# Seven block products for each 512 by 512 layer of the two mlp stages, on pairs of chunks

**Profile.** One profiled execution on the slowest core, in us unless ns is written; L12 is line 12 of the kernel. 1 busy time (PEld: TensorE's weight loads), 2 busy tenths in 40 slices (PEclk: granted clock), 3 DMA queues, 4 the chain that ended last, 5 costly groups with the idle time before them and its releaser, 6 DMA issues. The chain is left out here.

```text
span 1897.7 us, 24895 instructions
## 1 busy us (share of the span) xinstructions
PE 1647.4 (87%) x8741; PEld 879.9 (46%) x8789; DVE 940.0 (50%) x2172; ACT 796.4 (42%) x1280; POOL 308.0 (16%) x443
## 2 busy tenths in 40 slices
PE   6578895899997897899889998999679985989998
PEld 2325563344443465444444444666423333554665
DVE  6764338878783233411351004445833446864444
ACT  5253233466665332322132215222488865754221
POOL 1105131322322412100210004000100100023000
PEclk9698897799998899999989999999889997989999
DMA  4623105201000301000000002645231104304553
GB/s 103 251 62 152 44 23 142 82 27 52 27 27 32 139 29 41 0 1 0 0 1 0 0 0 67 137 111 118 51 91 32 32 2 111 105 30 99 116 121 89
DMA packets 56070, 120.92 MB, mean 64 GB/s; under 512 B 8423, under 2 KB 34695, under 8 KB 51155
## 3 DMA queue, kind: packets, MB, share of 16 engines
q1 hardware_dynamic: 53484, 114.34, 22.3%
q0 software_dynamic: 2432, 5.00, 0.8%
q10 hardware_dynamic: 39, 0.07, 0.0%
HBM read 86.17 MB, written 19.96 MB: 56 GB/s over the span
## 5 line engine op out<-in xcount | busy, mean ns | idle before, releaser
L1054 PE MATMUL psum<-f_h,w 128*128 128x512 f32 (+1 forms) x512 | 223.4, 594 | 8.7 <-ACT f_h L1025 6.2
L1872 DVE TENSOR_REDUCE a_most<-psum 128x1 f32<-128x512 f32 (+3 forms) x304 | 181.8, 655 | 30.9 <-PE psum L1718 20.2
L1830 ACT ACTIVATE a_probs<-psum 128x512 f32<-128x512 f32 (+1 forms) x304 | 155.4, 578 | 94.8 <-PE psum L1748 62.4
L2703 ACT ACTIVATE t_silu<-psum 128x512 f32<-128x512 f32 x136 | 81.2, 597 | 242.3 <-PE psum L2761 241.3
L2778 PEld LDWEIGHTS psum<-t_slot,t_hid 128*128 128x128 f32 x1024 | 132.6, 192 | 57.8 <-issue 49.9
L1054 PEld LDWEIGHTS psum<-f_h,w 128*128 128x128 f32 x512 | 96.0, 190 | 131.7 <-issue 118.9
L2131 ACT ACTIVATE ga_probs<-psum 128x1024 f32<-128x1024 f32 (+2 forms) x160 | 138.5, 951 | 24.1 <-PE psum L2045 23.7
L2874 DVE TENSOR_TENSOR t_prod<-t_silu,psum 128x512 f32<-128x512 f32 x104 | 71.6, 688 | 140.2 <-ACT t_silu L2703 140.2
L2778 PE MATMUL psum<-t_slot,t_hid 128*128 128x128 f32 x1024 | 135.0, 277 | 4.7 <-DVE t_hid L2865 4.7
L2761 PE MATMUL psum<-xnT,t_slot 128*128 128x512 f32 x256 | 132.1, 598 | 3.1 <-ACT t_silu L2703 3.1
L2766 PE MATMUL psum<-xnT,t_slot 128*128 128x512 f32 x256 | 131.0, 593 | 0.0
(11 more groups left out here) (402 smaller groups left out, 2736.9 us busy)
## 6 DMA issues: line engine op xcount, KB each, us to landing
t_spread<-factors SPq DMA_DIRECT2D x64, 512.0 KB, 6.4
m_experts<-experts_dram SPq DMA_DIRECT2D x14, 768.0 KB, 9.6
c_halves<-xnT SPq DMA_DIRECT2D x48, 128.0 KB, 2.3
t_slot<-experts_dram SPq DMA_DIRECT2D x32, 192.0 KB, 5.4
a_qs<-scratch_q SPq DMA_DIRECT2D x16, 288.0 KB
a_ks<-scratch_k SPq DMA_DIRECT2D x24, 192.0 KB
ga_qs<-scratch_q SPq DMA_DIRECT2D x16, 288.0 KB
la_qs<-scratch_q SPq DMA_DIRECT2D x16, 288.0 KB
```

Of the source, the lines that this page charges most:

```text
L1054: ins = pe.matmul(core.psum[:, HID[n % 2], :], w(name, i * HT + j), src, start=(i == 0), stop=(i == HT - 1))
L1830: act.activation(probs[:, (n * BLOCKS + b) % PROBS, h0:h0 + heads, 0:wide], src, ACT.Exp, scale=SCALE).then_inc(probs_ready, 1)
L1872: v.tensor_reduce(most[:, row, h0:h0 + heads, qt % KPH], src, AX.X, ALU.max).then_inc(max_read, 1)
```

**Timings so far.**

| What | Value |
|---|---|
| time, median of 3 runs | 1901.63 us (1895.53 to 1905.97) |
| span of the profiled execution | 1897.7 us |
| TensorE (PE) busy | 1647.4 us, 87% of the span |
| VectorE (DVE) busy | 940.0 us, 50% |
| ScalarE (ACT) busy | 796.4 us, 42% |
| GpSimd (POOL) busy | 308.0 us, 16% |
| hidden layers of both mlp stages, L1054, PE | 223.4 us busy, 8.7 us idle before |
| their output, L1060, PE | 30.7 us busy, 6.8 us idle before |
| gelu, L1025, ACT | 44.0 us busy, 206.4 us idle before |

**Reference program.**

```python
def _L2_ffn_ref(x, w1_w, w1_s, w2_w, w2_s, h1_w, h1_s, h2_w, h2_s, w3_w, w3_s):
    D_IN, D_HID = (128, 512)
    def _tlin(x, w, s):
        return jnp.einsum('bsi,oi->bso', x, w) * s
    h = jax.nn.silu(_tlin(x, w1_w, w1_s)) * _tlin(x, w2_w, w2_s)
    h = jax.nn.gelu(_tlin(h, h1_w, h1_s), approximate=False)
    h = jax.nn.gelu(_tlin(h, h2_w, h2_s), approximate=False)
    return _tlin(h, w3_w, w3_s)
...
    x = x + 0.5 * _L2_ffn_ref(_layernorm(x, axis=-1), ...)
    x = x + _L2_attn_ref(_layernorm(x, axis=-1), ...)
    x = x + 0.5 * _L2_ffn_ref(_layernorm(x, axis=-1), ...)
```

**Patch.** A 512 by 512 layer on two chunks is seen as a 2 by 2 block matrix (blocks of 256 by 256) times a 2 by 2 block matrix of activations (256 features by one chunk), and made with seven block products in place of eight. The sums of weight blocks (`joint`) are made by GpSimd at the start of the stage, those of activation blocks (`apart`) by VectorE. Partial sums in PSUM bank A are copied out by ScalarE (`kept`) while TensorE adds further products to the bank; VectorE adds the copies to banks B and C, and ScalarE takes the gelu. The chunk pairs (0, 1) and (3, 2) take turns: layer h1 of each, then layer h2 of each, four units in all. The outputs of chunks 0 and 1 stand behind the second product of the last unit, those of chunks 2 and 3 at the end of the stage. The loops over chunks are written out.

```diff
@@ -972,35 +972,89 @@
 
     nc = core.nc
     HT = 4
+    HALF = HT // 2
+    PAIRS = ((0, 1), (3, 2))
+    UNITS = 2 * len(PAIRS)
+    P1, P2, P6, P7, P5, P3, P4 = PRODUCTS = range(7)
+    S1, S2, S3, S4 = range(4)
+    T1, T2, T3, T4 = range(4)
+    C11, C22, C21 = range(3)
 
     def w(name, j=0):
         a, n = L2_COLS[name]
         return w2[:, a + j * P:a + (j + 1) * P] if n > HT else w2[:, a + j:a + j + 1]
+
+    def blocks_of(name):
+        a, n = L2_COLS[name]
+        whole = w2[:, a:a + n].rearrange("p (i o) -> p i o", o=HT * P)
+        return [[whole[:, HALF * i:HALF * (i + 1), HALF * P * o:HALF * P * (o + 1)] for i in range(2)] for o in range(2)]
 
     with ExitStack() as ctx:
         ln = LayerNorm(core, ctx, tag, ahead=ahead)
         gate = core.sb(ctx, tag + "gate", [P, 2, CH])
         h0 = core.sb(ctx, tag + "h0", [P, HT, N])
-        h1 = core.sb(ctx, tag + "h1", [P, HT, CH])
-        h2 = core.sb(ctx, tag + "h2", [P, HT, CH])
+        aside = core.sb(ctx, tag + "aside", [P, HT, 2 * CH])
+        joint = core.sb(ctx, tag + "joint", [P, 2, 4, HALF, HALF * P])
+        apart = core.sb(ctx, tag + "apart", [P, 4, HALF, CH])
+        kept = core.sb(ctx, tag + "kept", [P, 2, HALF, CH])
         y = core.sb(ctx, tag + "y", [P, TPC, D])
         gate_pe = core.sem(ctx, tag + "gate_pe")
         up_pe = core.sem(ctx, tag + "up_pe")
         silu_ready = core.sem(ctx, tag + "silu_ready")
         h0_ready = core.sem(ctx, tag + "h0_ready")
-        hid_pe = core.sem(ctx, tag + "hid_pe")
+        joint_ready = core.sem(ctx, tag + "joint_ready")
+        apart_ready = core.sem(ctx, tag + "apart_ready")
+        product_pe = core.sem(ctx, tag + "product_pe")
+        kept_ready = core.sem(ctx, tag + "kept_ready")
+        summed = core.sem(ctx, tag + "summed")
         gelu_ready = core.sem(ctx, tag + "gelu_ready")
         y_pe = core.sem(ctx, tag + "y_pe")
         scaled = core.sem(ctx, tag + "scaled")
         added = core.sem(ctx, tag + "added")
         following = norms(ctx)
         block = core.block(ctx)
-        GATE, UP, HID, Y = (0, 1), (2, 3), (0, 1), 4
-        GELUS = 2 * HT
+        GATE, UP, Y = (0, 1), (2, 3), (6, 7)
+        BANK_A, BANK_B, BANK_C = 0, 2, 4
+
+        def columns_of(u, side):
+            return slice(PAIRS[u % 2][side] * CH, (PAIRS[u % 2][side] + 1) * CH)
+
+        def source(u, i, side):
+            if u < 2:
+                return h0[:, i, columns_of(u, side)]
+            return aside[:, i, side * CH:(side + 1) * CH] if u == 2 else h0[:, i, side * CH:(side + 1) * CH]
+
+        def result(u, i, side):
+            if u in (0, 3):
+                return aside[:, i, side * CH:(side + 1) * CH]
+            at = (side if u == 1 else 2 + side) * CH
+            return h0[:, i, at:at + CH]
+
+        def multiplied(u, p, j):
+            return 2 * (len(PRODUCTS) * u + p) + j + 1
+
+        def copied(u, which, j):
+            return 6 * u + 2 * which + j + 1
+
+        def sum_of(u, which, j):
+            return 6 * u + 2 * which + j + 1
+
+        def parted(u, t, k):
+            return 8 * u + 2 * t + k + 1
 
         @block.gpsimd
         def _(g):
             ln.pool(g)
+            g.wait_ge(w2_in, 16)
+            for layer, name in enumerate(("h1T", "h2T")):
+                (a11, a12), (a21, a22) = blocks_of(name)
+                s1, s2, s3, s4 = (joint[:, layer, m, :, :] for m in range(4))
+                g.tensor_tensor(s1, a21, a22, ALU.add).then_inc(joint_ready, 1)
+                g.tensor_tensor(s3, a11, a21, ALU.subtract).then_inc(joint_ready, 1)
+                g.wait_ge(joint_ready, 4 * layer + 1)
+                g.tensor_tensor(s2, s1, a11, ALU.subtract).then_inc(joint_ready, 1)
+                g.wait_ge(joint_ready, 4 * layer + 3)
+                g.tensor_tensor(s4, a12, s2, ALU.subtract).then_inc(joint_ready, 1)
             for c in range(NC - 1):
                 for norm in following:
                     norm.pool(g, c)
@@ -1016,13 +1070,35 @@
                         act.wait_ge(h0_ready, n - 1)
                     act.wait_ge(gate_pe, n + 1)
                     act.activation(gate[:, n % 2, :], core.psum[:, GATE[n % 2], :], ACT.Silu, scale=w("s1", j)).then_inc(silu_ready, 1)
-            act.sem_inc(gelu_ready, 1)
-            with act.Fori(0, NC) as c:
-                for layer, dst, scale in ((0, h1, "sh1"), (1, h2, "sh2")):
-                    for j in range(HT):
-                        n = layer * HT + j
-                        act.wait_ge(hid_pe, c * GELUS + n + 1)
-                        act.activation(dst[:, j, :], core.psum[:, HID[n % 2], :], ACT.Gelu, scale=w(scale, j)).then_inc(gelu_ready, 1)
+
+            def keep(u, p, which, read_by):
+                for j in range(HALF):
+                    act.wait_ge(product_pe, multiplied(u, p, j))
+                    if u and read_by is not None:
+                        act.wait_ge(summed, sum_of(u - 1, read_by, j))
+                    dst = kept[:, which, j, :] if which < 2 else result(u, HALF + j, 1)
+                    act.activation(dst, core.psum[:, BANK_A + j, :], ACT.Copy).then_inc(kept_ready, 1)
+
+            def gelu(u, row, side, which=None):
+                scale = ("sh1", "sh2")[u // 2]
+                for j in range(HALF):
+                    dst = result(u, HALF * row + j, side)
+                    if which is None:
+                        act.wait_ge(product_pe, multiplied(u, P3, j))
+                        src = core.psum[:, BANK_A + j, :]
+                    else:
+                        act.wait_ge(summed, sum_of(u, which, j))
+                        src = dst
+                    act.activation(dst, src, ACT.Gelu, scale=w(scale, HALF * row + j)).then_inc(gelu_ready, 1)
+
+            for u in range(UNITS):
+                keep(u, P1, 0, C11)
+                gelu(u, 0, 0, C11)
+                keep(u, P6, 1, C21)
+                keep(u, P5, 2, None)
+                gelu(u, 1, 1, C22)
+                gelu(u, 0, 1)
+                gelu(u, 1, 0, C21)
 
         @block.tensor
         def _(pe):
@@ -1041,29 +1117,82 @@
                     if n >= 2:
                         pe.wait_ge(h0_ready, n - 1)
                     pe.matmul(core.psum[:, UP[n % 2], :], w("w2T", j), xc, start=True, stop=True).then_inc(up_pe, 1)
-            pe.wait_ge(h0_ready, NC * HT)
-            with pe.Fori(0, NC) as c:
-                for layer, name in ((0, "h1T"), (1, "h2T")):
-                    for j in range(HT):
-                        n = layer * HT + j
-                        pe.wait_ge(gelu_ready, c * GELUS + 1 + (n - 1 if n >= 2 else 0))
-                        if layer == 1 and j == 0:
-                            pe.wait_ge(gelu_ready, c * GELUS + 1 + HT)
-                        for i in range(HT):
-                            src = h0[:, i, bass.ds(c * CH, CH)] if layer == 0 else h1[:, i, :]
-                            ins = pe.matmul(core.psum[:, HID[n % 2], :], w(name, i * HT + j), src, start=(i == 0), stop=(i == HT - 1))
-                        ins.then_inc(hid_pe, 1)
-                pe.wait_ge(gelu_ready, c * GELUS + 1 + GELUS)
-                pe.wait_ge(added, c + 1)
+
+            def product(u, bank, j, lhs, rhs, first, last):
+                for k in range(HALF):
+                    ins = pe.matmul(core.psum[:, bank + j, :], lhs[:, k, j * P:(j + 1) * P], rhs(k), start=first and k == 0, stop=last and k == HALF - 1, skip_group_check=True)
+                ins.then_inc(product_pe, 1)
+
+            def outputs(c):
+                u, side = (2, c) if c < 2 else (3, 3 - c)
+                pe.wait_ge(gelu_ready, {0: 24, 1: 24, 2: 30, 3: 32}[c])
+                if c >= 2:
+                    pe.wait_ge(scaled, c - 1)
                 for t in range(TPC):
                     for i in range(HT):
-                        ins = pe.matmul(core.psum[:, Y, t * P:(t + 1) * P], h2[:, i, t * P:(t + 1) * P], w("w3T", i), start=(i == 0), stop=(i == HT - 1))
+                        ins = pe.matmul(core.psum[:, Y[c % 2], t * P:(t + 1) * P], result(u, i, side)[:, t * P:(t + 1) * P], w("w3T", i), start=(i == 0), stop=(i == HT - 1))
                 ins.then_inc(y_pe, 1)
+
+            pe.wait_ge(h0_ready, 2 * HT)
+            for u in range(UNITS):
+                layer = u // 2
+                (a11, a12), (a21, a22) = blocks_of(("h1T", "h2T")[layer])
+                s1, s2, s3, s4 = (joint[:, layer, m, :, :] for m in range(4))
+                if u >= 2:
+                    pe.wait_ge(gelu_ready, 8 * (u - 1))
+                for j in range(HALF):
+                    if u:
+                        pe.wait_ge(gelu_ready, 8 * (u - 1) + 4 + j + 1)
+                    elif j == 0:
+                        pe.wait_ge(silu_ready, NC * HT)
+                    product(u, BANK_A, j, a11, lambda k: source(u, k, 0), True, False)
+                for j in range(HALF):
+                    if u:
```

(99 more changed lines are left out.)

**Effect.** New time over old: 0.9826, so faster.

The changed kernel took 1864.66 us (median of 4 runs, 1863.40 to 1871.36), the kernel before 1900.02 us (median of 4 runs, 1895.53 to 1905.97): 0.9826 of it, 95% interval 0.9802 to 0.985, so 35.4 us less. The spans of the two profiled executions, 1897.7 and 1861.4 us, differ by 36.3 us.

What follows compares the result with a forecast made beforehand. The prediction took TensorE to bound both mlp stages. Its terms, 28.0 us of matmuls removed plus 14 us of stops hidden less 7 us given back, gave 35 us gained, so 1866 us, range 1856 to 1878 us.

Steps and rivals of the forecast that it cites:

- 32 matmuls gone, 28.0 us: Hidden layers of both mlp stages: 16 of 128 matmuls a stage go, 14.0 us each stage, 28.0 us for both.
- 14 us of the 15.5 us of stops hidden by taking turns: TensorE's idle time ahead of hidden layers (8.7 us) and eight output waits of 0.85 us: turns hide about 14 us.
- Copies, additions and subtractions of the units off the path: Each unit: added work takes at most 9.7 us each on ScalarE and VectorE, under TensorE's 24.5 us, so costs nothing.
- 7 us given back at the stages' ends, 5.2 and 1.5 us: Stage ends: normalisations before VectorE's last addition outlast the output by 5.2 us (first stage) and 1.5 us (second), counted 7 us.
- VectorE's subtractions beside the first phase may cost a microsecond or two: First phase of the mlp stages: VectorE's block subtractions may cost a microsecond or two, held by the range, not the sum.
- the forecast sum of 35 us: Whole kernel: 28.0 us of matmuls plus 14 us of stops less 7 us given back, 35 us gained.

**Why the prediction was right, and in which step it was not.**

The main cause of the 35.4 us is the work that TensorE no longer does: with all eight products put back, the block sums gone and the order of pairs kept, the kernel took 1890.15 us, 25.5 us more than the changed kernel's 1864.66 us and 10.2 us less than the kernel before (1900.3 us beside it). That kernel's second phases, from the first hidden matmul to the end of the last addition, were 27.5 us longer in the trace, which is the time of the 32 matmuls. Forecast were 1866 us, between 1856 and 1878.

- *32 matmuls gone, 28.0 us: right.* They were priced at 0.875 us from a layer that took 14.00 us; the trace after has 28 matmuls in 24.03 us, 0.858 us each, 27.5 us. Between the kernel with eight products and one with seven whose weight sums begin later, both without a stop in the hidden layers, 28.1 us were measured.
- *14 us of the 15.5 us of stops hidden by taking turns: right, and a little low.* 0.5 us of idle time is left. The reason given, that a unit's first products need nothing of the unit before it, holds for their data; in PSUM they wait until two gelus of that unit have emptied their bank, which was done in time. It covers all but 2.4 us: these were waits for the last tile of h0 ahead of a stage's hidden layers, and they went because the first unit begins on chunk 0, whose h0 is ready by then. And a stop costs more than its idle time: a chunk took 33.2 us from start to start (845.16 to 878.36 us) where 32 matmuls at 0.858 us and an output at 3.57 us (two lasted from 874.96 to 882.10 us) need 31.03 us, so its two stops of 0.78 and 0.85 us cost 2.17 us, not 1.63 us. Over eight chunks that is 4.3 us more. A kernel whose units wait for the gelus of the unit before, as they would have to without turns, took 1879.43 us; its second phases were 11.2 us longer than the changed kernel's, 1.9 us at each of six borders.
- *Copies, additions and subtractions of the units off the path: right.* TensorE goes through a unit in 24.03 us without a stop, though it adds to a PSUM bank again only when the copy out of it is done. ScalarE's copies took 0.60 us, its gelus 0.67 to 0.72 us, VectorE's additions 0.69 us and its subtractions 0.68 us, under 10 us an engine and unit.
- *7 us given back at the stages' ends, 5.2 and 1.5 us: right.* The last addition begins 4.7 us (911.94 against 907.23 us) and 1.6 us (1100.23 against 1098.59 us) after the last output. With the normalisations one place earlier in VectorE's order (on rows that lack the stage's output) it begins 0.03 us after it in the first stage, the two second phases are 5.9 us shorter, and the time was 1860.03 us.
- *"VectorE's subtractions beside the first phase may cost a microsecond or two": the step that failed.* The subtractions cost TensorE nothing: with all of them in place the wait below could be taken away. What did cost was given no price: GpSimd's sums of weight blocks. Beside them VectorE's four normalising instructions of the last chunk took 5.02 us where they had taken 1.12 us, the first tiles of h0 came late, and TensorE stood idle 3.6 us in the two stages together. With these sums begun after the first tile of h0 the four took 1.11 us, the wait was gone and the time was 1862.06 us, 2.6 us less by the medians, whose intervals overlap.

The terms as measured: 27.5 us of matmuls, 15.0 us of idle time and 4.3 us that the stops cost beyond it, less 6.3 us at the ends, less 3.8 us in the first phases (these grew by 1.4 us net although the 2.4 us of waits at their ends went) make 36.7 us, beside 36.5 us in the stages' four stretches and 36.3 us between the spans. That the forecast sum of 35 us came out so close is in part luck: two omissions, the 4.3 us and the 3.8 us, nearly cancel.

**What to carry to other kernels.**

Where one engine is busy all through a stage and the trace shows it at a steady pace, leaving out its instructions is worth their count times that pace, if the work put in their place has a neighbour to hide behind: check each engine's sum per unit, and each chain against the time until its result is asked for. Follow what an interleaved order moves to the end of a stage, where nothing hides it. And when an idle engine gets new work, look at what runs beside it at that moment, above all on VectorE beside GpSimd: a one-line delay gave back 3.6 us of waiting.

**What the runs showed of the hardware.**

VectorE and GpSimd, in the changed kernel's timeline at the start of the first mlp stage, merged by time:

```profile
764.33 1.27 POOL L1052 TENSOR_TENSOR f_joint<-w 128x512 f32<-128x512 f32 x1
764.46 5.02 DVE L163 TENSOR_SCALAR xn_row<-x,meanvar,rstd 128x128 f32<-128x128 f32 x4 [0.55 <-POOL rstd L180]
765.56 1.27 POOL L1053 TENSOR_TENSOR f_joint<-w 128x512 f32<-128x512 f32 x1
...
766.79 1.27 POOL L1055 TENSOR_TENSOR f_joint<-f_joint,w 128x512 f32<-128x512 f32 x1
...
768.14 1.26 POOL L1057 TENSOR_TENSOR f_joint<-w,f_joint 128x512 f32<-128x512 f32 x1
769.36 1.28 POOL L1052 TENSOR_TENSOR f_joint<-w 128x512 f32<-128x512 f32 x1
769.40 1.40 DVE L1201 SCALAR_TENSOR_TENSOR f_h<-psum,w,f_gate 128x512 f32<-128x512 f32 x2
...
770.20 1.13 PE L1119 MATMUL psum<-xnT,w 128*128 128x512 f32 x2 [1.59 <-DVE f_h L1201]
```

The same four of VectorE before the change, with nothing on GpSimd beside them:

```profile
766.60 1.12 DVE L163 TENSOR_SCALAR xn_row<-x,meanvar,rstd 128x128 f32<-128x128 f32 x4 [0.54 <-POOL rstd L180]
```

Beside the sums, the four instructions of VectorE that read one SBUF tile keep step with the four of GpSimd, 1.25 us each in place of 0.28 us, and end at 769.48 us, with the fourth of GpSimd; GpSimd's own keep their 1.27 us. The instructions of VectorE that follow, which read one tile from PSUM and one from SBUF, took 0.75 us as before, beside GpSimd sums of the same kind. The Trainium skill, page "SBUF — State Buffer", section "Who interferes with whom", says that VectorE and GpSimd share one pair of SBUF ports, that a VectorE `tensor_scalar` in a two-port mode is blocked for the whole of a GpSimd instruction that came first, and that a VectorE instruction with at most one SBUF input outside those modes isn't; by that rule the first four should each wait out a GpSimd instruction and the later ones none, and the trace agrees on both (1.25 us against GpSimd's 1.27 us, and 0.75 us). Which mode the four were in no run here shows.

Second, the price of a stop of TensorE, which is more than the idle time that a row names: 25.91 us from start to start of a unit with a stop of 1.61 us, where a unit without one lasts 24.03 us, so 1.88 us.
